# Four convolution-like layers on one core: channel and pixel axes innermost in the sampled tables, the scan stage spread over 12 sample tiles instead of 16, and six dense groups in the last image

## The chip, the cores and the metric

The kernel runs on one core of a Trainium2 chip. The metric is the device time in microseconds of one execution. It is 29501.22 us before the change (median of 3 runs, 29493.23 to 29503.09). The engines are named as in the profile: PE is TensorE, DVE VectorE, ACT ScalarE, POOL GpSimd, SP SyncE.

## What is computed

The input is 4 images of 256 channels and 64 x 64 pixels in fp32. Four layers follow each other, each as `x = x + layer(groupnorm(x))`:

- Layer 0: a Mamba block on four slices of 64 (2 x 32) channels: a causal convolution of 4 taps, a selective scan over the 4096 pixels with 16 states a channel, a gate, and a projection of all 256 channels.
- Layer 1: deformable convolution of the DCNv3 kind. Each pixel has 16 groups of 16 channels and 9 taps a group, so 144 points. For each point an offset gives a place between four pixels of the projected image:

```python
samp = v00 * (wx0 * wy0 * m00) + v01 * (wx1 * wy0 * m01) + v10 * (wx0 * wy1 * m10) + v11 * (wx1 * wy1 * m11)
out = jnp.sum(samp * mk[..., None], axis=3)     # over the 9 taps of a group
```

- Layer 2: a deformable convolution with 9 points a pixel for all channels together.
- Layer 3: shifted-window attention, 8 heads, windows of 8 x 8.

The change touches layer 1 and what runs beside it.

## The kernel before

**Phases.** `norm_phase`, then `scan_phase` "first" (layer 0's scan of image 0) and `finish_phase` "finish" (its projection, and the tables of layer 1). Then three times `both_phase` (both0 to both2): it samples image b for layer 1, and beside it scans and finishes image b + 1. Then `sample_phase` "last" samples image 3 alone, with nothing beside it. `repad_phase`, `table_phase`, `deform_phase` and `attention_phase` follow and are not touched.

**A sample tile** is 128 pixels, one a partition; an image has `TILES` = 32. Of a tile, `prepare` (lines 1099, 1200, 1274) makes offsets, the softmax of the mask, positions, the index of each of the 144 points (line 893) and the four corner weights (line 902). POOL then gathers one point of all pixels with each instruction (line 1081): four corners of 16 channels, 256 bytes a pixel, into `quads[:, j]`, of which there are two by turns. For tile t POOL waits until its index is written (line 1072) and until the tile two before it, which used the same buffer, is summed (line 1075). `combine` (line 1299) waits for the gathers, multiplies `quads` by the weights (line 1309), sums 36 products for each channel of a group (line 1313), and PE projects the result. In each `unit`, `prepare` of the next tile comes first, then `combine` of this one.

**Dense tiles.** For the last `groups` of the 16 groups (4 of them, `DENSE_GROUPS`) nothing is gathered in tiles from `FIRST_DENSE` on: 108 gathers stay. The image lies in SBUF as 256 blocks of 5 x 5 pixels (`SPOTS` = 25), a block a partition in two chunks, split into three bf16 parts (`begin`, lines 1223 and 1323, from staged fp32 rows). For each point PE measures the distance to each block (line 1150), ACT makes a one-hot row of it (line 1245), and six matmuls of 400 columns fetch the block (line 1158, `fetch`). DVE multiplies its 400 values by the weights of the 25 pixels (line 1380) and, after three points (a round: `TRIPLE`), sums 1200 products to 16 channels (line 1385). So 4 groups are 36 points and 12 rounds a tile. The buffers for products and weights lie in the part of `quads` that isn't gathered. `features` (line 1337) makes block numbers and pixel weights for the next tile.

**A both phase** has two halves, in an order that is the same on every engine. In the scan stage (`SCAN_ROUNDS` = 2 loops) an engine runs two scan units and then one sample unit, eight times a loop: 32 scan units beside 16 full tiles. A scan unit is 512 pixels of 64 channels, 16 states, each with a drive, a scan and a read on DVE (lines 676, 683, 690); it ends with `yout` on line 701. In the dense half the finish of the next image runs beside the other 16 tiles: `project(k)` ahead of eight of them, `spread(k)` ahead of eight. `spread` makes the depthwise convolution and the table that the next image's gathers read: PE computes 128 rows with four corners (lines 1587, 1589), DVE copies two corners (line 1707) and ACT two (line 1630), and SP stores them; the last `spread` also makes the blocks, 50 spots in four tiles (lines 1567, 1645, 1710).

The layout of a group in the table is (corner, channel), 4 x 16 words; that of a block is (pixel, channel), 25 x 16 words; a reduce over corners or pixels therefore reads every 16th word.

## Time and profile before

| | |
|---|---|
| median of 3 runs | 29501.22 us |
| the profiled execution | 29472.77 us, span 29471.0 us |
| norm, first scan | 0 to 2583 us |
| finish of image 0 | 2583 to 3300 us |
| both0, both1, both2 | 3300 to about 20450 us |
| both0: scan stage, dense half | last reduces end at 6562.9 and at 9064.5 us |
| last image | to 25021.8 us |
| repad, table2, deform, attention | to 29471 us |

The profile is one execution taken by the hardware profiler. Busy time is given for each engine. PE's granted clock is given as a share of its full speed. "Idle before" is the time that an engine stood still ahead of an instruction, put down to what ended it. Records of buffers that exist twice carry one name, and both0, both1 and both2 share the names that begin with `both`.

### The profile page before, as it was taken

How to read it: one execution, taken by the hardware profiler on the slowest of the kernel's cores; microseconds unless marked ns; L12 is line 12 of the kernel's file. 1: busy time of each engine (PE TensorE's matmuls, PEld its weight loads, DVE VectorE, ACT ScalarE, POOL GpSimd, SP SyncE). 2: the span in 40 equal slices, each digit the busy share in tenths (PEclk: the TensorE clock that was granted, in tenths of full speed). 3: DMA queues.
4: the chain of work that ended last, by engine and by line, in shares of the span. 5: the costliest groups of instructions: out<-in, count | busy, mean ns of one | idle time of the engine just before them, and what ended most of it. 6: DMA issues, size and time to landing. Idle time of an engine off the chain costs nothing. (4 is left out here: it accounts for less than half of the span.)

```text
span 29471.0 us, 220066 instructions
## 1 busy us (share of the span) xinstructions
PE 16598.5 (56%) x61800; PEld 8418.1 (29%) x61800; DVE 17996.1 (61%) x24740; ACT 7801.9 (26%) x13852; POOL 16965.6 (58%) x16720
## 2 busy tenths in 40 slices
PE   4666755545575455446744554576444333588766
PEld 1222411112332111123411112233222111488733
DVE  5775367666555666665566676555555555388745
ACT  3442133322112333211133332111111111233333
POOL 0000277777765777777567777775777777155400
PEclk7776566667666666676666666766677666699989
DMA  1000111111111111111111111111111111788711
GB/s 49 5 4 27 41 29 30 30 34 41 42 42 29 29 30 30 38 39 44 38 30 30 29 30 42 39 43 37 29 28 28 28 28 32 254 299 299 259 34 28
DMA packets 1186765, 1676.55 MB, mean 57 GB/s; under 512 B 406800, under 2 KB 694088, under 8 KB 1183244
## 3 DMA queue, kind: packets, MB, share of 16 engines
q0 software_dynamic: 663552, 1114.66, 14.9%
q1 hardware_dynamic: 446348, 426.51, 4.8%
q10 hardware_dynamic: 76032, 125.86, 1.1%
q8 instruction: 328, 5.37, 0.1%
q14 instruction: 505, 4.14, 0.0%
HBM read 1371.54 MB, written 294.28 MB: 57 GB/s over the span
## 5 line engine op out<-in xcount | busy, mean ns | idle before, releaser
L1081 POOL DMA_INDIRECT both_sample_quads<-table,both_sample_index x12096 | 12310.0, 1018 | 4318.3 <-issue 4149.0
L1081 POOL DMA_INDIRECT last_quads<-table,last_index x3456 | 3480.0, 1007 | 1077.0 <-issue 1052.9
L1158 PE MATMUL both_sample_ps_dense<-both_sample_parts,both_sample_hot 128*128 128x400 bf16 x10368 | 2109.6, 343 | 598.7 <-DVE both_sample_quads L1380 598.7
L1123 PE MATMUL both_sample_ps_both<-both_sample_ident,both_sample_y 128*128 128x128 f32 x192 | 66.1, 448 | 3775.3 <-DVE both_sample_y L1313 3775.3
L505 PE MATMUL both_scan_ps_y<-both_scan_read,both_scan_ident 128*128 128x512 f32 x3072 | 2141.5, 787 | 45.4 <-DVE both_scan_read L690 45.4
L1067 POOL MEMSET both_sample_ones<- 1x128 f32 x3 | 0.6, 194 | 3673.6 <-POOLq L57 3673.6
L2055 POOL DMA_INDIRECT deform_quads<-table,deform_index x1152 | 1144.4, 993 | 1683.6 <-issue 1096.0
L683 DVE TENSOR_TENSOR_SCAN both_scan_state<-both_scan_decay,both_scan_carry,both_scan_drive 128x512 f32<-128x512 f32 x1344 | 1720.3, 1280 | 282.6 <-DVE both_scan_drive L676 220.9
L497 PE MATMUL both_scan_ps_c<-both_scan_split,both_scan_pick 96*128 96x512 bf16 x1536 | 741.1, 483 | 1816.3 <-DVE both_scan_read L690 1814.7
L2201 DVE SCALAR_TENSOR_TENSOR deform_cols<-deform_quads,deform_weight,deform_cols 128x256 f32<-128x256 f32 x3456 | 1506.0, 482 | 350.0 <-ACT deform_cols L2133 304.4
L1158 PE MATMUL last_ps_dense<-last_parts,last_hot 128*128 128x400 bf16 x6912 | 1409.0, 343 | 405.6 <-DVE last_quads L1380 405.5
L676 DVE TENSOR_TENSOR both_scan_drive<-both_scan_dtx,both_scan_drive 128x512 f32<-128x512 f32 x1536 | 1059.8, 690 | 857.4 <-PE both_scan_drive L497 849.5
L1309 DVE TENSOR_TENSOR both_sample_quads<-both_sample_quads,both_sample_weight 128x9216 f32<-128x9216 f32 (+1 forms) x96 | 822.9, 8572 | 1102.3 <-DMA both_sample_quads<-table,both_sample_index 1096.3
L1158 PEld LDWEIGHTS both_sample_ps_dense<-both_sample_parts,both_sample_hot 128*128 128x128 bf16 x10368 | 992.5, 100 | 1536.3 <-DVE both_sample_quads L1380 831.4
L1313 DVE TENSOR_REDUCE both_sample_y<-both_sample_quads 128x256 f32<-128x9216 f32 (+1 forms) x96 | 1304.9, 13593 | 3.3
L1385 DVE TENSOR_REDUCE both_sample_quads<-both_sample_quads 128x16 f32<-128x1200 f32 x576 | 1250.5, 2171 | 19.8
L1380 DVE TENSOR_TENSOR both_sample_quads<-both_sample_ps_dense,both_sample_quads 128x400 f32<-128x400 f32 x1728 | 933.2, 567 | 480.9 <-PE both_sample_ps_dense L1158 479.3
L2100 PE MATMUL deform_ps_out<-deform_turned,deform_weights 128*128 128x128 f32 x9216 | 1175.0, 284 | 5.8 <-ACT deform_turned L2148 5.5
L1245 ACT ACTIVATE both_sample_hot<-both_sample_ps_both,both_sample_nearest 128x384 bf16<-128x384 f32 x1152 | 667.5, 579 | 1807.4 <-PE both_sample_ps_both L1150 1807.4
L2100 PEld LDWEIGHTS deform_ps_out<-deform_turned,deform_weights 128*128 128x128 f32 x9216 | 1130.7, 201 | 11.1 <-issue 10.4
L1216 ACT ACTIVATE both_sample_y_turned<-both_sample_ps_both 128x256 f32<-128x256 f32 x96 | 36.8, 383 | 4132.8 <-PE both_sample_ps_both L1123 4132.8
L1123 PEld LDWEIGHTS both_sample_ps_both<-both_sample_ident,both_sample_y 128*128 128x128 f32 x192 | 27.7, 203 | 3843.4 <-DVE both_sample_y L1313 3843.4
(495 smaller groups left out, 34303.7 us busy)
## 6 DMA issues: line engine op xcount, KB each, us to landing
both_sample_quads<-table,both_sample_index POOLq DMA_INDIRECT x12096
table<-table_quads ACTq DMA_DIRECT2D x144, 512.0 KB, 3.1
table<-both_finish_room SPq DMA_DIRECT2D x108, 512.0 KB, 2.7
last_quads<-table,last_index POOLq DMA_INDIRECT x3456, 2.4
deform_win<-padded SPq DMA_DIRECT2D x128, 264.0 KB, 7.0
table_win<-padded SPq DMA_DIRECT2D x144, 195.0 KB, 2.6
padded<-repad_padded SPq DMA_DIRECT2D x4, 4675.0 KB, 14.1
table<-finish_room SPq DMA_DIRECT2D x36, 512.0 KB, 2.6
```

The lines of the kernel that those rows point to most:

```text
L505: last = nc.tensor.matmul(ps_y[:, b, :], ident[:, :], read[:, n % 2, b * BANK:(b + 1) * BANK], start=n == 0, stop=n == STATES - 1)
L676: nc.vector.tensor_tensor(drive[:, i, :], dtx[:, j, :], drive[:, i, :], ALU.mult).then_inc(drive_ready, 1)
L683: nc.vector.tensor_tensor_scan(state[:, i, :], decay[:, n % DA_SLOTS, :], drive[:, i, :], carry[:, n:n + 1] if c else 0.0, ALU.mult, ALU.a ...
L1081: pool.indirect_dma_start(out=smp.quads[:, j, n * size:(n + 1) * size], out_offset=None, in_=table, in_offset=bass.IndirectOffsetOnAxis(ap ...
L1158: last = nc.tensor.matmul(dense.ps[u % 2][:, 0:SPOTS * GC], dense.hot[:, k % 2, c, i * P:(i + 1) * P], dense.parts[:, c, k // TRIPLE, part ...
L1309: chain.link(nc.vector.tensor_tensor(quads.rearrange("p (m c) -> p m c", c=GC), quads.rearrange("p (m c) -> p m c", c=GC), smp.weight[:, j ...
L1313: nc.vector.tensor_reduce(near.rearrange("p (g c) -> p g c", c=GC), quads.rearrange("p (g m c) -> p g c m", m=TAPS * CORNERS, c=GC), AX.X, ...
L1380: nc.vector.tensor_tensor(dense.product(k % 2)[:, i].rearrange("p (e c) -> p e c", c=GC), dense.ps[u % 2][:, 0:SPOTS * GC].rearrange("p (e ...
L1385: nc.vector.tensor_reduce(dense.partial[:, k, :], dense.product(k % 2).rearrange("p t (e c) -> p c (t e)", c=GC), AX.X, ALU.add).then_inc( ...
L2055: pool.indirect_dma_start(out=smp.quads[:, j, n * quad:(n + 1) * quad], out_offset=None, in_=table, in_offset=bass.IndirectOffsetOnAxis(ap ...
L2100: last = nc.tensor.matmul(ps_out[j][:, o, 0:P], weight[:, k, o * P:(o + 1) * P], turned[:, k, :], start=k == 0, stop=k == BLOCKS - 1)
L2201: last = nc.vector.scalar_tensor_tensor(out=cols[:, j, tap, :], in0=smp.quads[:, j, at:at + C], scalar=smp.weight[:, j, tap, corner:corner ...
```

## The change

The order of axes changes in the two tables: a group of the gather table becomes (channel, corner), a block of the dense parts (channel, pixel). Products keep that order, and both reduces sum over the innermost axes. The copies that fill the table and the parts therefore write with a step. In a both phase the scan stage takes 12 sample tiles: each of its two loops has six, after 3, 3, 2, 3, 3 and 2 scan units. The other 20 tiles are dense: eight with `project`, eight with `spread`, four with nothing beside them. In the last image six groups are dense, so 90 points are gathered and 54 points (18 rounds) go through matmuls; its blocks, made in both2, have 96 words a spot instead of 64, in six spot tiles.

```diff
--- before.py
+++ after.py
@@ -923,8 +923,11 @@
 ROUNDS = TILES // ROUND
 
 
-DENSE_GROUPS = (4, 4, 4, 4)
-FIRST_DENSE = (TILES // 2, TILES // 2, TILES // 2, 0)
+SCAN_TILES = 12
+SCAN_ROUNDS = 2
+SCAN_UNITS = (3, 3, 2, 3, 3, 2)
+DENSE_GROUPS = (4, 4, 4, 6)
+FIRST_DENSE = (SCAN_TILES, SCAN_TILES, SCAN_TILES, 0)
 
 
 class Dense:
@@ -964,7 +967,7 @@
         return self.staging(self.block_words).rearrange("p (e g c) -> p g e c", g=self.groups, c=GC)
 
     def part_view(self, c, part):
-        return self.parts[:, c, :, part, :].rearrange("p g (e c) -> p g e c", c=GC)
+        return self.parts[:, c, :, part, :].rearrange("p g (c e) -> p g e c", c=GC)
 
     def product(self, j):
         return self.spare[:, j, 0:TRIPLE * SPOTS * GC].rearrange("p (t m) -> p t m", t=TRIPLE)
@@ -1057,10 +1060,10 @@
                 sp.wait_ge(split_done, c + 1)
                 sp.dma_start(dense.staging(dense.block_words), dense.blocks[c * P:(c + 1) * P, :]).then_inc(staged, 16)
 
-        def unit(r, c, last_round, dense_now, dense_next):
-            if not (last_round and c >= ROUND - 2):
-                sp.wait_ge(out_ready, r * ROUND + c + 3)
-                load(r * ROUND + c + 2, c % 2)
+        def unit(r, per, c, left, dense_now, dense_next):
+            if left >= 2:
+                sp.wait_ge(out_ready, r * per + c + 3)
+                load(r * per + c + 2, c % 2)
         return None, begin, unit, None
 
     def gpsimd(pool):
...
@@ -1307,11 +1310,10 @@
             dve.wait_ge(gathered[j], 16 * points)
             quads = smp.quads[:, j, 0:points * CORNERS * GC]
             chain.link(nc.vector.tensor_tensor(
-                quads.rearrange("p (m c) -> p m c", c=GC), quads.rearrange("p (m c) -> p m c", c=GC),
-                smp.weight[:, j, 0:points].rearrange("p n k -> p (n k)").unsqueeze(2).broadcast_to((P, points * CORNERS, GC)),
-                ALU.mult))
+                quads.rearrange("p (n c k) -> p n c k", c=GC, k=CORNERS), quads.rearrange("p (n c k) -> p n c k", c=GC, k=CORNERS),
+                smp.weight[:, j, 0:points].unsqueeze(2).broadcast_to((P, points, GC, CORNERS)), ALU.mult))
             nc.vector.tensor_reduce(near.rearrange("p (g c) -> p g c", c=GC),
-                                    quads.rearrange("p (g m c) -> p g c m", m=TAPS * CORNERS, c=GC), AX.X,
+                                    quads.rearrange("p (g t c k) -> p g c t k", t=TAPS, c=GC, k=CORNERS), AX.XY,
                                     ALU.add).then_inc(y_ready, 1)
             dve.wait_ge(product_ready, n)
             dve.wait_ge(stored[j], fills * 16)
@@ -1377,24 +1379,24 @@
                 for i in range(TRIPLE):
                     u = k * TRIPLE + i
                     dve.wait_ge(dense_ready, place(d, k) * TRIPLE + i + 1)
-                    nc.vector.tensor_tensor(dense.product(k % 2)[:, i].rearrange("p (e c) -> p e c", c=GC),
-                                            dense.ps[u % 2][:, 0:SPOTS * GC].rearrange("p (e c) -> p e c", c=GC),
-                                            dense.weight[:, u, :].unsqueeze(2).broadcast_to((P, SPOTS, GC)),
+                    nc.vector.tensor_tensor(dense.product(k % 2)[:, i].rearrange("p (c e) -> p c e", c=GC),
+                                            dense.ps[u % 2][:, 0:SPOTS * GC].rearrange("p (c e) -> p c e", c=GC),
+                                            dense.weight[:, u, :].unsqueeze(1).broadcast_to((P, GC, SPOTS)),
                                             ALU.mult).then_inc(multiplied, 1)
                 dve.wait_ge(multiplied, place(d, k + 1) * TRIPLE + 2)
                 nc.vector.tensor_reduce(dense.partial[:, k, :],
-                                        dense.product(k % 2).rearrange("p t (e c) -> p c (t e)", c=GC), AX.X,
+                                        dense.product(k % 2).rearrange("p t (c e) -> p c t e", c=GC), AX.XY,
                                         ALU.add).then_inc(reduced, 1)
 
         prepare(1, 0, 1)
 
-        def unit(r, c, last_round, dense_now, dense_next):
-            n = r * ROUND + c + 1
-            if not (last_round and c == ROUND - 1):
-                prepare(n + 1, 1 - c % 2, r * (ROUND // 2) + (c + 1) // 2 + 1)
+        def unit(r, per, c, left, dense_now, dense_next):
+            n = r * per + c + 1
+            if left:
+                prepare(n + 1, 1 - c % 2, r * (per // 2) + (c + 1) // 2 + 1)
             if dense_now:
                 sample_blocks(n)
-            combine(n, c % 2, r * (ROUND // 2) + c // 2 + 1, sparse if dense_now else POINTS,
+            combine(n, c % 2, r * (per // 2) + c // 2 + 1, sparse if dense_now else POINTS,
                     n - first if dense_now else None)
             if dense_next:
                 features(n + 1)
@@ -1447,7 +1449,7 @@
     gn = GroupNorm(s, "gn", consts[:, 1, :], ps_norm[:, 0, 0:2 * HALVES].rearrange("p (a h) -> p a h", h=HALVES))
     ps_quads = [ps.rearrange("p a (k c) -> p (a k) c", c=C) for ps in (ps_norm[:, :, :], ps_proj[:, :, :])]
 
-    dst = [quads[:, j, :].rearrange("p (g k c) -> p k g c", g=GROUPS, k=CORNERS) for j in range(2)]
+    dst = [quads[:, j, :].rearrange("p (g c k) -> p k g c", g=GROUPS, k=CORNERS) for j in range(2)]
     src = [ps_quads[j].rearrange("p k (g c) -> p k g c", g=GROUPS) for j in range(2)]
 
     def grid(h):
@@ -1802,7 +1804,8 @@
                 if restart is not None:
                     restart()
                 for c in range(ROUND):
-                    unit(r, c, last_round, True, not (last_round and c == ROUND - 1))
+                    left = ROUND - 1 - c if last_round else ROUND
+                    unit(r, ROUND, c, left, True, left > 0)
 
             if isinstance(dense, tuple):
                 begin, features = dense
@@ -1837,9 +1840,6 @@
             gpsimd_of(pool)
 
 
-SCAN_ROUNDS = ROUNDS // 2
-
-
 def both_phase(nc, name, scan, finish, sample):
 
 
@@ -1864,14 +1864,16 @@
             sample_restart, dense, sample_unit, sample_end = sample_part
 
             with eng.Fori(0, SCAN_ROUNDS) as r:
-                for c in range(ROUND):
-                    if c == 0 and sample_restart is not None:
-                        sample_restart()
-                    for u in range(2 * c, 2 * c + 2):
+                if sample_restart is not None:
+                    sample_restart()
+                u = 0
+                for c, units in enumerate(SCAN_UNITS):
+                    for _ in range(units):
                         if u % SCANS == 0 and scan_restart is not None:
                             scan_restart()
                         scan_unit(r * 2 + u // SCANS, u % SCANS, False)
-                    sample_unit(r, c, False, False, False)
+                        u += 1
+                    sample_unit(r, len(SCAN_UNITS), c, TILES, False, False)
             if scan_end is not None:
                 scan_end()
             if sample_restart is not None:
@@ -1879,16 +1881,19 @@
             if isinstance(dense, tuple):
                 begin, features = dense
                 begin()
-                features(SCAN_ROUNDS * ROUND + 1)
+                features(SCAN_TILES + 1)
             else:
                 dense()
-            for r, part in ((SCAN_ROUNDS, project), (SCAN_ROUNDS + 1, spread)):
-                if sample_restart is not None and r > SCAN_ROUNDS:
+            for c in range(SCAN_TILES, TILES):
+                k = c - SCAN_TILES
+                if k and k % CHUNKS == 0 and sample_restart is not None:
                     sample_restart()
-                for c in range(ROUND):
-                    last = r == ROUNDS - 1 and c == ROUND - 1
-                    part(c)
-                    sample_unit(r, c, r == ROUNDS - 1, True, not last)
+                if k < CHUNKS:
+                    project(k)
+                elif k < 2 * CHUNKS:
+                    spread(k - CHUNKS)
+                left = TILES - 1 - c
+                sample_unit(0, 0, c, left, True, left > 0)
             for end in (finish_end, sample_end):
                 if end is not None:
                     end()
```

## Rows read from the trace of the kernel before

**Rows 1.** Page, part 1: busy us, share of the span, instructions

```profile
PE 16598.5 (56%) x61800; PEld 8418.1 (29%) x61800; DVE 17996.1 (61%) x24740; ACT 7801.9 (26%) x13852; POOL 16965.6 (58%) x16720
```

**Rows 2.** Line 1313 by stretch: count, ns min/median/max, first and last start us

```profile
L1313 DVE TENSOR_REDUCE both_sample_y<-both_sample_quads x16: 15511/15514/15516, 3645.8 to 6547.4; 128x256 f32<-128x9216 f32 x16
...
L1313 DVE TENSOR_REDUCE both_sample_y<-both_sample_quads x8: 11672/11672/11673, 7868.6 to 9052.8; 128x192 f32<-128x6912 f32 x8
...
L1313 DVE TENSOR_REDUCE both_sample_y<-both_sample_quads x6: 11672/11672/11673, 8034.2 to 8860.5; 128x192 f32<-128x6912 f32 x6
...
L1313 DVE TENSOR_REDUCE last_y<-last_quads x32: 11671/11673/11674, 20617.9 to 25010.1; 128x192 f32<-128x6912 f32 x32
```

**Rows 3.** Groups (busy us, mean ns | idle before, releaser): both0; last image

```profile
L1309 DVE TENSOR_TENSOR both_sample_quads<-both_sample_quads,both_sample_weight 128x9216 f32<-128x9216 f32 x16 | 156.5, 9780 | 276.1 <-DMA both_sample_quads<-table,both_sample_index 276.1
...
L1309 DVE TENSOR_TENSOR both_sample_quads<-both_sample_quads,both_sample_weight 128x6912 f32<-128x6912 f32 x16 | 117.9, 7366 | 93.6 <-DMA both_sample_quads<-table,both_sample_index 91.7 <-DVE both_sample_y L1303 1.9
...
L1309 DVE TENSOR_TENSOR last_quads<-last_quads,last_weight 128x6912 f32<-128x6912 f32 x31 | 228.8, 7381 | 1204.8 <-DMA last_quads<-table,last_index 1204.8
```

**Rows 4.** Groups, POOL, 15 tiles of the scan stage of both0

```profile
L1081 POOL DMA_INDIRECT both_sample_quads<-table,both_sample_index x2161 | 2199.7, 1018 | 703.1 <-issue 703.1
```

**Rows 5.** Line 1309: first and last start, scan stage and eight project tiles

```profile
L1309 DVE TENSOR_TENSOR both_sample_quads<-both_sample_quads,both_sample_weight x16: 9757/9774/9817, 3636.0 to 6537.5; 128x9216 f32<-128x9216 f32 x16
...
L1309 DVE TENSOR_TENSOR both_sample_quads<-both_sample_quads,both_sample_weight x8: 7358/7359/7430, 6708.0 to 7685.8; 128x6912 f32<-128x6912 f32 x8
```

**Rows 6.** Groups, DVE: both0 and attention, mean ns of one

```profile
L1385 DVE TENSOR_REDUCE both_sample_quads<-both_sample_quads 128x16 f32<-128x1200 f32 x192 | 416.8, 2171 | 6.6
...
L2509 DVE TENSOR_REDUCE attention_top<-attention_logit 128x8 f32<-128x512 f32 x128 | 87.8, 686 | 4.4
...
L902 DVE TENSOR_TENSOR both_sample_weight<-both_sample_scaled_y,both_sample_part 128x288 f32<-128x288 f32 x64 | 37.9, 673 | 1.1
...
L898 DVE TENSOR_TENSOR both_sample_scaled_y<-both_sample_part,both_sample_mask 128x288 f32<-128x288 f32 x32 | 14.7, 460 | 1.1
```

**Rows 7.** Timeline, DVE, one dense round: start us, us

```profile
21229.15 1.04 DVE L1380 TENSOR_TENSOR last_quads<-last_ps_dense,last_quads 128x400 f32<-128x400 f32 x2
...
21231.00 0.57 DVE L1380 TENSOR_TENSOR last_quads<-last_ps_dense,last_quads 128x400 f32<-128x400 f32 x1 [0.80 <-PE last_ps_dense L1158]
...
21233.70 1.04 DVE L1380 TENSOR_TENSOR last_quads<-last_ps_dense,last_quads 128x400 f32<-128x400 f32 x2
```

**Rows 8.** Timeline, PE: six matmuls before the second round, and later

```profile
21219.73 2.20 PE L1158 MATMUL last_ps_dense<-last_parts,last_hot 128*128 128x400 bf16 x6
...
21229.77 1.19 PE L1158 MATMUL last_ps_dense<-last_parts,last_hot 128*128 128x400 bf16 x6 [1.00 <-DVE last_quads L1380]
```

**Rows 9.** Line 701, end of a scan unit: first scan, then both0

```profile
L701 DVE SCALAR_TENSOR_TENSOR first_yout<-first_xnc,first_col,first_ps_stage x32: 737/739/741, 552.8 to 2573.7; 64x512 f32<-64x512 f32 x32
...
L701 DVE SCALAR_TENSOR_TENSOR both_scan_yout<-both_scan_xnc,both_scan_col,both_scan_ps_stage x32: 737/739/741, 3517.5 to 6502.3; 64x512 f32<-64x512 f32 x32
```

**Rows 10.** Timeline, DVE and POOL around a multiply; a gather in the last image

```profile
5167.42 0.31 DVE L893 TENSOR_TENSOR both_sample_index<-both_sample_place,both_sample_group 128x144 uint32<-128x144 f32 x1
...
5182.66 9.80 DVE L1309 TENSOR_TENSOR both_sample_quads<-both_sample_quads,both_sample_weight 128x9216 f32<-128x9216 f32 x1 [12.39 <-DMA both_sample_quads<-table,both_sample_index]
...
5183.91 9.37 POOL L1081 DMA_INDIRECT both_sample_quads<-table,both_sample_index  x1 [0.30 <-issue]
...
21220.09 1.18 POOL L1081 DMA_INDIRECT last_quads<-table,last_index  x1 [0.30 <-issue]
```

**Rows 11.** Timeline, DVE, in a spread tile: last table copy, first dense multiply

```profile
8449.15 0.69 DVE L1707 COPY both_finish_room<-both_finish_ps_norm 128x512 f32<-128x512 f32 x1 [11.92 <-PE both_finish_ps_norm L1589]
...
8467.03 0.58 DVE L1380 TENSOR_TENSOR both_sample_quads<-both_sample_ps_dense,both_sample_quads 128x400 f32<-128x400 f32 x1
```

**Rows 12.** Groups, DVE, last tile of both0, copies of spots

```profile
L1710 DVE COPY both_finish_room<-both_finish_ps_proj 128x512 f32<-128x512 f32 x2 | 1.4, 692 | 44.4 <-PEq L1571 44.4
```

**Rows 13.** Windows, one dense loop: us, busy by engine, granted clock, DMA

```profile
21225.00:21279.00 54.00, 39.84 (x224) 20.93 (x224) 43.97 (x48) 11.60 (x20) 40.78 (x44) 1.00 0.15 27
```

14 lines of the change are left out of this document (7 added, 7 removed).

## The prediction

> **What bounds the kernel now.** I read the page first, then the reduce of line 1313 by stretch (it ends every sample tile, so two of them are a tile apart), then what its multiply on line 1309 waited for, the gathers, and one round of a dense loop.
>
> The page gives DVE 61%, POOL 58%, PE 56% of the span [rows 1]: no engine is full, each stage has its own limit. In an image's scan stage 16 reduces run from 3645.8 to 6547.4, 193.4 us a tile [rows 2], and the multiplies waited 276.1 us for gathers [rows 3]: POOL is the bound, with 144 gathers at 1.34 us from start to start ((2199.7 + 703.1) / 2161) [rows 4]. The last image goes at (25010.1 - 20617.9) / 31 = 141.7 us a tile [rows 2], 1204.8 / 31 = 38.9 of it waiting for gathers [rows 3]: POOL again; DVE's own chain is 102.8. In the dense half of the other images eight tiles with `project` take 977.8 us from first multiply to last [rows 5], of which 91.7 are such waits [rows 3], so a chain of 126.6; tiles with `spread` go at 165.3 [rows 2] without them: there the bound is the chain of DVE and PE.
>
> **The reduces read in order.** Line 1385 takes each next element 16 words on, 2171 ns for 1200 [rows 6]; line 1313 takes 15.51 us for 9216 and 11.67 for 6912 [rows 2]: 1.69 ns an element. A reduce that reads neighbours takes 686 ns for 512 [rows 6], and the multiply grows by (9780 - 7366) / 2304 = 1.05 ns an element [rows 3], so 1.05 and a fixed 0.15 us. By that 1200 cost 1.41 us (-0.76), 9216 9.8 (-5.7), 6912 7.4 (-4.3), 5760 6.2. The new inner runs are 4 and 25 words long, which no row shows; the ends are 1.05 and 1.69, and I take 1.05, since most steps go to a neighbour. The multiplies move the same elements, so nothing is taken for them.
>
> The Trainium skill, "Vector Engine (DVE) Microarchitecture Reference", Measured stream behaviour on trn2, asks for runs of two or more neighbouring words from an 8-byte boundary and gives 1.30 against 1.05 for pairs on an odd word. Runs of 25 begin on an odd word every second time; the second rival is what that would do here.
>
> One round is 4.55 us (21229.15 to 21233.70): two multiplies, 0.80 of waiting for the third fetch, its multiply, the reduce of 2.17 [rows 7]. PE waits 1.00 of it for a multiply [rows 8]. With the reduce 0.76 shorter the round is 3.79 and PE's wait 0.24; PE is late next. Twelve rounds give -9.1, with the reduce over the sparse groups -13.4 a dense tile.
>
> **The scan in 12 tiles.** A scan unit alone takes (2573.7 - 552.8) / 31 = 65.2 us. Beside sampling, 31 distances between units sum to 2984.8 [rows 9]; less 31 x 65.2 and 15/16 of the waits of 276.1, the 15 sample parts between them are 47.0 each, now 41.3. A tile with three units is 195.6 + 41.3 = 236.9 of DVE's time and hides its gathers. A pair would be 171.7, but a new wait appears: POOL may begin a fill only when its index is written, and `prepare` runs behind the scan units. The index of the next tile is written at 5167.42 [rows 10]; the multiply of this one could start at 5182.66 less its wait of 12.39, 3 us later. Until now POOL was still busy then and the wait was hidden. From now on every fill starts there, takes 193, and behind it comes the pair with 172: it waits about 20, and a pair tile stays at 193. First tile: 3517.5 + 130.4 + 27.8 (last unit to reduce, 6502.3 to 6547.4, less its wait of 17.3) + 9.8 = 3685.5; then 7 x 236.9 + 4 x 193: the stage ends at 6116, not 6563: **-447**. Without the late index it would be -532. Queued on SP, a tile's loads stand behind three units' waits, not two; they are for two tiles on.
>
> **Twenty dense tiles, not 16.** In the first eight POOL stays the bound: it has eight fills back to back, 6537.5 to 7685.8 = 1148 [rows 5], and the chain (161 + 7 x 113) is shorter, so the shorter reduces there buy nothing: **+1**. `spread` tiles keep the chain as their bound: 175.4 (7693.2 to 7868.6) becomes 162.4, six of 165.3 become 152.3, the one with the spots 192.3 becomes 196.5, since it is now not the last and contains a `prepare` (8449.15 to 8467.03 without the copy, 17.2) [rows 11]: 1273 for 1360, **-87**. Four plain tiles follow with nothing of a finish in them. Their first index is written 12 rounds and 3 us before the previous multiply, so four fills of 142 start 63 us early: 522 us with latency, **+522**. An image: -447 + 1 - 87 + 522 = -11, three **-32**. So the trade of tiles eats nearly all that the shorter reduces give: POOL gives up 36 x 4 gathers an image, but in the scan stage DVE takes over before that is collected.
>
> **Costs of the order.** Line 902 writes 4 words apart, 673 ns, its neighbour 898 with as many elements 460 [rows 6]: +0.74 ns an element. The table copies now write so, +0.4 us each, but DVE waits 11.92 for PE before such a copy [rows 11]; only a tile's last shows (in the 1273); uncovered it would be 14 an image. Splitting the blocks (`begin`) writes and reads 25 apart, eight operations of 1600 elements, 0 to 20 us, taken at 10 by the same price: in the first dense tile, hidden behind the fills.
>
> The Trainium skill, "SBUF — State Buffer", Door 1: The DMA port swizzle, says that an fp32 stride of up to 4 is free in a 16-byte line; by it the copies would cost nothing. Line 902 says otherwise, and either way the sum moves under 12 us.
>
> **Six groups in the last image.** 90 gathers for 108. One gather in each fill lasts as long as DVE's multiply (9.37 in the scan stage [rows 10] beside 9.78 [rows 3]), so the others are (141.7 - 7.4) / 107 = 1.255 apart, and a fill of 90 takes 89 x 1.255 + 6.2 = 117.9. The index comes early here, the fills run back to back. DVE: 102.8 - 54.6 + 18 x 3.79 - 1.2 - 5.5 (fewer sparse words) + 1.2 (wider features) = 110.9: POOL stays the bound by 7. The first fill ends at 20587.9, 31 more and 12.4 make 24255 for 25021.8: **-766**. The larger `begin` delays the first tile only, and no fill waits for that. Blocks for it are made in both2: 50 spots of 96 columns, not 64; DVE waits 44.4 for two of four such tiles [rows 12]; 0 to half of 89 more, taken at **+16**.
>
> **Sum**: -32 - 766 + 16 = -782. The profiled span is 29471.0, its execution 29472.8, 28 under the median 29501.2; from the median **28720**.
>
> **Rivals.**
> 1. Forecast, 0.72. A fill is known to 1.5 us, 16 of them an image, T to 1: 28,600 to 28,830.
> 2. Runs of 25 at half the penalty, 0.08: round 4.2, an image +23, last chain 118: 28,830. At the full penalty, 0.05: round 4.55, last chain 125: 29,100. For: no row shows a broken run; against: 24 steps of 25 go to a neighbour.
> 3. The order brings nothing at all, 0.06: T 47, +123 an image, last chain 128 (-419): 29,470, no change.
> 4. Gathers at 1.48 us as in [rows 10], start to start, beside 54 multiplies a tile, 0.03: fill 139, last image -85: 29,400.
> 5. **Slower**, 0.04: TensorE at its lower level through the dense loops. The granted clock is 1.00 (2.4 GHz) in the loop of 21225 to 21279 [rows 13], and six matmuls take 1.19; before it (1.2 GHz) 2.20 [rows 8]. A round would be 6.9, the last image's tile 167, other images +370: 31,380. It decides from a round of 5.0, where all gains are used up. For: half as much more one-hot work a tile; against: the clock has risen inside each loop, and the new ones are denser.
> The rest, 0.02, is something unseen.
>
> **Numbers.** 28,560 to 29,120 holds 1 and 2, 0.85. A measurement here can tell 0.2% (59 us) from no change. Rivals 1, 2, 4 and half of the rest are faster, 3 is the same: faster 0.89, same 0.06, slower 0.05.
>
> **What would show it.** In the scan stage reduces of 9.8 us, 237, 237 and 193 apart, waits before line 1309 in every third tile alone; 1200 in 1.4 us; `spread` at 152; four plain tiles over 500; last image at 118 with 7 us of wait. Wrong: pair tiles at 172 (-80 an image), line 1385 above 1.6, a last tile above 121.

## The result, and the profile after

The changed kernel takes **28734.65 us** (median of 4 runs, 28713.87 to 28740.93), beside 29499.62 us of the kernel before on the same chip: a ratio of 0.974, 95% interval 0.9723 to 0.9757. The forecast was 28720.

The profiled execution took 28,713.9 us, the shortest of the four; all sums by stage below are of its trace. The page, part 1 (busy us, share of the span, instructions); it answers [rows 1]:

```profile
PE 17836.2 (62%) x68628; PEld 9065.6 (32%) x68628; DVE 17696.0 (62%) x26254; ACT 8411.0 (29%) x14586; POOL 16030.7 (56%) x15712
```

POOL has 935 us less (the gathers given up), PE 1238 us more (the one-hot matmuls). The shares tell little again; the stages do. The sparse reduce (of the gathered products) is on line 1315 now. By stretch, as in [rows 2]: scan stage, `project` tiles, `spread` tiles and plain tiles of the first image, and the last image (count, ns min/median/max, first and last start in us):

```profile
L1315 DVE TENSOR_REDUCE both_sample_y<-both_sample_quads x12: 9752/9753/9754, 3675.1 to 6109.5; 128x256 f32<-128x9216 f32 x12
...
L1315 DVE TENSOR_REDUCE both_sample_y<-both_sample_quads x8: 7353/7353/7353, 6298.3 to 7267.8; 128x192 f32<-128x6912 f32 x8
...
L1315 DVE TENSOR_REDUCE both_sample_y<-both_sample_quads x8: 7352/7353/7354, 7430.7 to 8516.3; 128x192 f32<-128x6912 f32 x8
...
L1315 DVE TENSOR_REDUCE both_sample_y<-both_sample_quads x4: 7353/7353/7353, 8613.2 to 9040.6; 128x192 f32<-128x6912 f32 x4
...
L1315 DVE TENSOR_REDUCE last_y<-last_quads x32: 6152/6153/6154, 20634.4 to 24262.5; 128x160 f32<-128x5760 f32 x32
```

Each stage ends with its last reduce. The scan stage ends at 6109.5 + 9.75 = 6119.3 (forecast 6116), the `project` tiles 1156 us later (1143), the `spread` tiles 1248 us after that (1273), the plain ones another 524 us (522), at 9048.0. Before the change this image ended at 9064.5 [rows 2]: 16.6 us gained. The next two changed by -13.0 and +2.8, the last image takes 3867.1 us for 4593.5, and what follows 5.7 us less. -16.6 - 13.0 + 2.8 - 726.4 - 5.7 = -758.9, and the spans differ by 29471.0 - 28712.1 = 758.9.

The groups of DVE (busy us, mean ns of one, idle before and what ended it), which answer [rows 3] and [rows 6]: scan stage; dense stage of the same image; last image.

```profile
L1312 DVE TENSOR_TENSOR both_sample_quads<-both_sample_quads,both_sample_weight 128x9216 f32<-128x9216 f32 x12 | 117.2, 9766 | 89.8 <-DMA both_sample_quads<-table,both_sample_index 88.2 <-DVE both_sample_weight L902 1.6
...
L1387 DVE TENSOR_REDUCE both_sample_quads<-both_sample_quads 128x16 f32<-128x1200 f32 x240 | 336.7, 1403 | 8.3
...
L1312 DVE TENSOR_TENSOR last_quads<-last_quads,last_weight 128x5760 f32<-128x5760 f32 x31 | 191.3, 6171 | 208.9 <-DMA last_quads<-table,last_index 208.0 <-DVE last_y L1306 0.9
```

Every reduce goes at the rate of neighbours: 1403 ns for 1200 words (was 2171 [rows 6]), 9753 for 9216, 7353 for 6912, and the multiplies keep theirs. In the scan stage DVE still waits for gathers, 88.2 us in 12 tiles, and in the last image 208 / 31 = 6.7 us a tile.

Where the 88.2 us are, the timeline of DVE shows (start us, us, idle before in brackets), one tile of three scan units and the pair behind it:

```profile
4565.72 0.31 DVE L893 TENSOR_TENSOR both_sample_index<-both_sample_place,both_sample_group 128x144 uint32<-128x144 f32 x1
4568.76 9.76 DVE L1312 TENSOR_TENSOR both_sample_quads<-both_sample_quads,both_sample_weight 128x9216 f32<-128x9216 f32 x1 [0.19 <-DVE both_sample_weight L902]
...
4761.74 9.82 DVE L1312 TENSOR_TENSOR both_sample_quads<-both_sample_quads,both_sample_weight 128x9216 f32<-128x9216 f32 x1 [22.97 <-DMA both_sample_quads<-table,both_sample_index]
```

and of POOL, the first gather of the fill that this index releases:

```profile
4567.14 1.04 POOL L1084 DMA_INDIRECT both_sample_quads<-table,both_sample_index  x1 [45.74 <-issue]
```

POOL had stood still for 45.74 us and starts 1.4 us after the index. The fill lasts to 4761.7; DVE had the pair's work done 23 us earlier.

### The profile page after: what moved, and what is told of

The parts are those of the page before. It is cut to its first block and busy times, and to the rows that moved or that the text cites. A ratio compares the mean times of both kernels' runs of the same rounds, so it can differ in the third digit from the quotient of the medians.

```text
span 28712.1 us, 236999 instructions
## 1 busy us (share of the span) xinstructions
PE 17836.2 (62%) x68628; PEld 9065.6 (32%) x68628; DVE 17696.0 (62%) x26254; ACT 8411.0 (29%) x14586; POOL 16030.7 (56%) x15712
## 5 line engine op out<-in xcount | busy, mean ns | idle before, releaser
L1084 POOL DMA_INDIRECT both_sample_quads<-table,both_sample_index x11664 | 11907.7, 1021 | 5017.9 <-issue 4791.9
L1084 POOL DMA_INDIRECT last_quads<-table,last_index x2880 | 2935.4, 1019 | 902.0 <-issue 877.8
L1161 PE MATMUL both_sample_ps_dense<-both_sample_parts,both_sample_hot 128*128 128x400 bf16 x12960 | 2638.5, 343 | 248.1 <-DVE both_sample_quads L1382 248.1
L1161 PE MATMUL last_ps_dense<-last_parts,last_hot 128*128 128x400 bf16 x10368 | 2087.4, 340 | 186.1 <-DVE last_quads L1382 186.1
L1161 PEld LDWEIGHTS both_sample_ps_dense<-both_sample_parts,both_sample_hot 128*128 128x128 bf16 x12960 | 1241.0, 100 | 1421.0 <-DVE both_sample_quads L1382 537.4
L1312 DVE TENSOR_TENSOR both_sample_quads<-both_sample_quads,both_sample_weight 128x6912 f32<-128x6912 f32 (+1 forms) x96 | 793.8, 8268 | 1311.5 <-DMA both_sample_quads<-table,both_sample_index 1301.2
L1382 DVE TENSOR_TENSOR both_sample_quads<-both_sample_ps_dense,both_sample_quads 128x400 f32<-128x400 f32 x2160 | 1167.9, 568 | 612.4 <-PE both_sample_ps_dense L1161 610.4
L1161 PEld LDWEIGHTS last_ps_dense<-last_parts,last_hot 128*128 128x128 bf16 x10368 | 984.2, 99 | 1102.8 <-DVE last_quads L1382 416.2
L1382 DVE TENSOR_TENSOR last_quads<-last_ps_dense,last_quads 128x400 f32<-128x400 f32 x1728 | 933.8, 568 | 480.9 <-PE last_ps_dense L1161 474.1
L601 ACT ACTIVATE both_scan_decay<-both_scan_dt,both_scan_a_neg 128x512 f32<-128x512 f32 x1536 | 1075.0, 713 | 136.2 <-DVE both_sample_out L1321 105.8
```

The lines of the kernel that those rows point to most:

```text
L601: nc.scalar.activation(decay[:, n % DA_SLOTS, :], dt[:, c % 2, :], ACT.Exp, scale=a_neg[:, n:n + 1]).then_inc(decay_ready, 1)
L1084: pool.indirect_dma_start(out=smp.quads[:, j, n * size:(n + 1) * size], out_offset=None, in_=table, in_offset=bass.IndirectOffsetOnAxis(ap ...
L1161: last = nc.tensor.matmul(dense.ps[u % 2][:, 0:SPOTS * GC], dense.hot[:, k % 2, c, i * P:(i + 1) * P], dense.parts[:, c, k // TRIPLE, part ...
L1312: chain.link(nc.vector.tensor_tensor(quads.rearrange("p (n c k) -> p n c k", c=GC, k=CORNERS), quads.rearrange("p (n c k) -> p n c k", c=G ...
L1382: nc.vector.tensor_tensor(dense.product(k % 2)[:, i].rearrange("p (c e) -> p c e", c=GC), dense.ps[u % 2][:, 0:SPOTS * GC].rearrange("p (c ...
```

## The experiments

All ratios are to the kernel before, timed on the same chip in the same rounds. The runs are from several chips, on which the kernel before took 29,499 to 29,515 us, and an interval is about 95 us wide: differences of a few tens of us between two of these kernels rest on the stages of the traces, not on the times. "Order new" is that of both tables; a diff below shows the main lines of an edit.

| kernel | scan tiles | order | groups, last image | us | ratio, 95% interval |
|---|---|---|---|---|---|
| before | 16 | old | 4 | 29,499 to 29,515 | 1 |
| changed | 12 | new | 6 | 28,735 | 0.974 (0.9723 to 0.9757) |
| order alone | 16 | new | 4 | 29,191 | 0.9898 (0.9882 to 0.9915) |
| six groups alone | 16 | old | 6 | 29,068 | 0.9849 (0.9833 to 0.9866) |
| order undone | 12 | old | 6 | 29,420 | 0.9969 (0.9956 to 0.9981) |
| table's order undone | 12 | blocks new | 6 | 28,958 | 0.9815 (0.9799 to 0.9831) |
| blocks' order undone | 12 | table new | 6 | 29,133 | 0.9875 (0.9858 to 0.9891) |
| **tiles undone** | 16 | new | 6 | 28,461 | 0.9643 (0.9627 to 0.9659) |
| early index | 12 | new | 6 | 28,489 | 0.9655 (0.9639 to 0.9671) |
| spread tiles apart | 12 | new | 6 | 28,564 | 0.9682 (0.9666 to 0.9698) |
| splits in sequence | 12 | new | 6 | 28,703 | 0.9733 (0.9717 to 0.9749) |
| those three | 12 | new | 6 | 28,217 | 0.9569 (0.9553 to 0.9585) |
| **those three** | 14 | new | 6 | **28,008** | 0.9495 (0.9479 to 0.9511) |
| early index and splits | 16 | new | 6 | 28,453 | 0.9645 (0.9629 to 0.9661) |

**1. Sixteen scan tiles again.**

```diff
-SCAN_TILES = 12
-SCAN_UNITS = (3, 3, 2, 3, 3, 2)
+SCAN_TILES = 16
+SCAN_UNITS = (2,) * 8
```

> The changed kernel with 16 tiles beside the scan again, two scan units a tile; the order of the tables and the six groups stay. My theory: with the reduces in order a scan tile of two units has 172 us of VectorE work and is bound by GpSimd's fill of 193.4 us, a tile of three units costs 236.9 us, and a dense tile costs 142.7; taking four tiles out of the scan stage therefore brings nothing, since the third unit (65.2 us) is paid in full where only 21 us of wait were free. Sixteen tiles: scan stage 3114 us instead of 2653 us, dense stage 2406 instead of 2944, an image 77 us shorter, so about 28,505 us (28,440 to 28,570), faster than both kernels. Rival: the change's gain in an image comes from having fewer full fills of 144 points (four fills of 193.4 less, four of 142.7 more, 203 us an image); then 16 tiles are slower than the changed kernel, up to 29,340 us. At no effect: 28,735 us.

Measured 28,461: the tile count of the change costs 274 us; without it the images are 89.7, 86.2 and 85.4 us shorter. In the scan stage every tile waits for POOL's gathers; the group of the multiply, 15 of its tiles:

```profile
L1312 DVE TENSOR_TENSOR both_sample_quads<-both_sample_quads,both_sample_weight 128x9216 f32<-128x9216 f32 x15 | 146.4, 9761 | 305.1 <-DMA both_sample_quads<-table,both_sample_index 305.1
```

305.1 / 15 = 20.3 us of waiting a tile, for 276.1 / 16 = 17.3 before [rows 3], and the stage ends at 6557.6 us for 6562.9: the shorter reduce brings it 5 us. A third scan unit costs 65.2 us of DVE's time where 20 were free.

**2. The early index.** `prepare` of the next tile goes behind the first scan unit, on every engine; the rest of the sample unit stays.

```diff
-                    for _ in range(units):
+                    for i in range(units):
+                        if i == 1:
+                            sample_unit(r, len(SCAN_UNITS), c, TILES, False, False, 1)
...
-                    sample_unit(r, len(SCAN_UNITS), c, TILES, False, False)
+                    sample_unit(r, len(SCAN_UNITS), c, TILES, False, False, 2)
```

> The changed kernel, with the preparation of the next tile (which writes the index that GpSimd's fill waits for) put behind the first scan unit of a tile instead of behind its last, on every engine. My theory: the waits of 21 to 23 us in every third scan tile stand there because GpSimd starts that fill only when the index is written, behind three scan units; with an early index the three-unit tiles keep 237 us, the two-unit tiles fall from 193 to 172 us, an image is 75 to 86 us shorter: 28,490 us (28,450 to 28,560). Rival: GpSimd's fill of 193 us is the bound of these tiles whenever it starts, or the scan units slow down because the preparation now cuts into their pipeline: two-unit tiles stay at 193 us, 28,735 us or, at 5 us a scan unit lost (96 of them), 29,200 us.

Measured 28,489. The reduces and the multiplies of the scan stage:

```profile
L1319 DVE TENSOR_REDUCE both_sample_y<-both_sample_quads x12: 9752/9753/9753, 3672.3 to 6039.2; 128x256 f32<-128x9216 f32 x12
...
L1316 DVE TENSOR_TENSOR both_sample_quads<-both_sample_quads,both_sample_weight 128x9216 f32<-128x9216 f32 x12 | 116.9, 9743 | 0.0
```

No tile waits any more; the stage is DVE's alone and 70.3 us shorter, pairs at 172.5 to 174, tiles of three at 237 to 240. The rival is out: POOL can do such a fill in time, if it is let go in time.

**3. Order and groups, one by one.** The kernel before with six groups alone, and the changed kernel with both orders undone (the edits of part 4 together, but with the splits looped as in the kernel before).

```diff
-DENSE_GROUPS = (4, 4, 4, 4)
+DENSE_GROUPS = (4, 4, 4, 6)
```

> The kernel before with six groups by one-hot matmuls in the last image, nothing else changed. My theory: GpSimd's fill falls to 118 us a tile, but VectorE's chain with 18 rounds of 4.55 us takes its place at 128 to 130 us: 31 tiles by 12.5 to 14.3 us less, 29,060 to 29,110 us. Rival: the fill sets the tile with the old order too, at 118.6 us: 31 tiles by 23.7 us, 28,765 us. By a second rival the one-hot rounds bring nothing: 29,500 us.

> The changed kernel with both orders undone (channels innermost in the corners' table and in the blocks), 12 scan tiles and six groups kept. My theory: the reduces go back to 1.57 us (1200 elements: 2.2 us), a round to 4.55 us; the scan stage grows by some 46 us, a dense tile of a plain kind by about 9 us where it is bound by VectorE, an image by 122 to 140 us, and a tile of the last image goes from 118.6 us (GpSimd's fill) to 128 to 130 us (VectorE's chain of 18 rounds), 32 of them some 300 to 365 us: 29,400 to 29,520 us, so that 12 tiles and six groups without the order bring next to nothing over the kernel before (29,500). Rival: counts of tiles and groups carry the gain, the order is hidden under GpSimd's fills: 28,735 to 28,850 us.

Measured 29,068 and 29,420. Both have the same last image, its reduce of 9.75 us each 128 us after the last, and no wait for gathers (six groups alone):

```profile
L1313 DVE TENSOR_REDUCE last_y<-last_quads x32: 9752/9753/9755, 20654.9 to 24615.7; 128x160 f32<-128x5760 f32 x32
...
L1309 DVE TENSOR_TENSOR last_quads<-last_quads,last_weight 128x5760 f32<-128x5760 f32 x31 | 190.9, 6158 | 5.9 <-DVE last_y L1303 5.9
```

(24615.7 - 20654.9) / 31 = 127.8 us; the wait of 38.9 us for gathers [rows 3] is gone, DVE's chain is the bound. The complement is the order without the groups: 16 scan tiles as in part 1, and

```diff
-DENSE_GROUPS = (4, 4, 4, 6)
+DENSE_GROUPS = (4, 4, 4, 4)
```

> The kernel before with the order of both tables alone: 16 scan tiles, four groups in every image. The four kernels timed so far give the share of the last part by difference. My theory: in the images the order removes VectorE's time only where VectorE is late (the spread tiles, 165.3 to 152.6 us, and the last reduces), so an image takes 5595 us as with 16 tiles and six groups, and the last image stays at GpSimd's fill of 142.3 us with VectorE waiting some 60 us a tile: 32 tiles by 142.3 - 118.8 = 23.5 us more than with 16 tiles and six groups (28,461), 29,210 us (29,150 to 29,270). The parts then aren't additive: order alone about -300, six groups alone -447, both -1054. Rival: the parts are additive, the order is worth the same 607 us with four groups as with six, 28,910 us.

Measured 29,191. Its last image:

```profile
L1315 DVE TENSOR_REDUCE last_y<-last_quads x32: 7352/7353/7353, 20315.7 to 24729.7; 128x192 f32<-128x6912 f32 x32
...
L1312 DVE TENSOR_TENSOR last_quads<-last_quads,last_weight 128x6912 f32<-128x6912 f32 x31 | 228.6, 7376 | 1636.6 <-DMA last_quads<-table,last_index 1636.6
```

142.4 us a tile, 52.8 of it waiting: with four groups the faster DVE buys the last image nothing. Order alone is -308, six groups alone -447, both -1054: 299 us belong to neither. By the traces they lie in the last image: it takes 4593.5 us before, 4621.3 with the order alone (28 more), 4158.9 with six groups alone and 3870.5 with both, which is 316 less than the two effects added. With four groups POOL is the bound and hides the order; with six it is DVE, and the order takes the tile from 127.8 to 117.2 us.

**4. One order undone at a time.** The table's, with its multiply back to words in a row:

```diff
-                                    quads.rearrange("p (g t c k) -> p g c t k", t=TAPS, c=GC, k=CORNERS), AX.XY,
+                                    quads.rearrange("p (g m c) -> p g c m", m=TAPS * CORNERS, c=GC), AX.X,
...
-    dst = [quads[:, j, :].rearrange("p (g c k) -> p k g c", g=GROUPS, k=CORNERS) for j in range(2)]
+    dst = [quads[:, j, :].rearrange("p (g k c) -> p k g c", g=GROUPS, k=CORNERS) for j in range(2)]
```

> The changed kernel with the order of the corners' table undone (channels innermost), the blocks' order, 12 tiles and six groups kept. My theory, by the durations of the changed kernel: the sparse reduce is 5.7 us longer in a scan tile and 4.3 us in a dense one; in scan tiles of three units and in the spread tiles that lies on VectorE's chain, in the others GpSimd's fill hides it: 78 to 84 us an image; in the last image VectorE's chain is 114 us and stays under the fill of 118.8 us, so nothing: 28,975 us (28,930 to 29,010). Rival: the sparse reduce carries the order's gain in the last image too, 3.7 us in each of 32 tiles: 29,090 us.

The blocks', with its multiply back to words in a row, and the splits looped over channels first:

```diff
-        return self.parts[:, c, :, part, :].rearrange("p g (c e) -> p g e c", c=GC)
+        return self.parts[:, c, :, part, :].rearrange("p g (e c) -> p g c e", c=GC)
...
-                                        dense.product(k % 2).rearrange("p t (c e) -> p c t e", c=GC), AX.XY,
+                                        dense.product(k % 2).rearrange("p t (e c) -> p c (t e)", c=GC), AX.X,
```

> The changed kernel with the order of the blocks undone (channels innermost), the table's order, 12 tiles and six groups kept; and the splits at the beginning of the dense half loop so that they write bf16 elements with a step of 16 (32 bytes) where the changed kernel has a step of 25 (50 bytes) and the turned one none. My theory on the time: a round is 4.55 us again; eight spread tiles an image are 9 us longer, 64 us an image, and a tile of the last image is set by VectorE's chain of 124.7 us instead of the fill of 118.8: 28,735 + 192 + 190 = 29,117 us (29,060 to 29,170). On the splits: if any step in the bf16 writes costs, ScalarE's two take about 7.4 us each as with 25; if it is a step that is no whole number of 4-byte words, they take about 2.9 us as with none. I expect the first.

Measured 28,958 (+223 over the changed kernel) and 29,133 (+398). The table's order gives nothing in the last image, the blocks' order sets its bound:

```profile
L1312 DVE TENSOR_TENSOR last_quads<-last_quads,last_weight 128x5760 f32<-128x5760 f32 x32 | 197.3, 6164 | 87.5 <-DMA last_quads<-table,last_index 84.5 <-DVE last_y L1306 2.9
```

with the table's old order (2.6 us of waiting a tile, tile at 117.1), and with the blocks' old order

```profile
L1312 DVE TENSOR_TENSOR last_quads<-last_quads,last_weight 128x5760 f32<-128x5760 f32 x32 | 197.1, 6158 | 6.2 <-DVE last_y L1306 6.2
```

no wait for gathers and 124.2 us a tile, near the 125 that the second rival had given for a full penalty.

**5. The splits in `begin`.** The same views, looped over in the order of the parts:

```diff
-        return self.staging(self.block_words).rearrange("p (e g c) -> p g e c", g=self.groups, c=GC)
+        return self.staging(self.block_words).rearrange("p (e g c) -> p g c e", g=self.groups, c=GC)
...
-        return self.parts[:, c, :, part, :].rearrange("p g (c e) -> p g e c", c=GC)
+        return self.parts[:, c, :, part, :].rearrange("p g (c e) -> p g c e", c=GC)
```

> The changed kernel, with the loop of the splits at the beginning of the dense half turned: they read the staged blocks with a step and write the bf16 parts one behind the other, instead of reading in sequence and writing with a step of 25 elements (50 bytes). The same values. My theory: the step in the bf16 writes is what makes them 4.6 ns an element (7449 ns for 1600); with the step in the fp32 reads alone they cost at most the 1.8 times of the table's copies, 2.0 to 3.5 us each, some 60 us of VectorE's chain less 25 in an image; of these some 18 us an image are on the path (the first dense tile took 186 us where GpSimd's fill allows 161), and none in the last image, whose tiles are set by GpSimd's fills from the second on: 28,680 us (28,640 to 28,730). Rival: the cost is that of any step of this size, on the reading or the writing side: 7.4 us again, 28,735 us.

Groups around the first dense tile of the first image: in the kernel before,

```profile
L1226 ACT ACTIVATE both_sample_parts<-both_sample_quads 128x1600 bf16<-128x1600 f32 x2 | 3.1, 1536 | 21.4 <-DMA both_sample_quads<-blocks 21.4
L1333 DVE TENSOR_TENSOR both_sample_parts<-both_sample_quads,both_sample_parts 128x1600 bf16<-128x1600 f32 x2 | 3.6, 1825 | 3.2 <-ACT both_sample_parts L1228 3.2
```

in the changed kernel,

```profile
L1229 ACT ACTIVATE both_sample_parts<-both_sample_quads 128x1600 bf16<-128x1600 f32 x2 | 14.9, 7449 | 26.9 <-DMA both_sample_quads<-blocks 26.9
L1335 DVE TENSOR_TENSOR both_sample_parts<-both_sample_quads,both_sample_parts 128x1600 bf16<-128x1600 f32 x2 | 14.8, 7404 | 15.0 <-ACT both_sample_parts L1231 15.0
```

with the loop turned,

```profile
L1229 ACT ACTIVATE both_sample_parts<-both_sample_quads 128x1600 bf16<-128x1600 f32 x2 | 5.8, 2888 | 21.7 <-DMA both_sample_quads<-blocks 21.7
L1335 DVE TENSOR_TENSOR both_sample_parts<-both_sample_quads,both_sample_parts 128x1600 bf16<-128x1600 f32 x2 | 5.7, 2854 | 5.9 <-ACT both_sample_parts L1231 5.9
```

and with the blocks' old order, written with a step of 16 (the kernel of part 4):

```profile
L1229 ACT ACTIVATE both_sample_parts<-both_sample_quads 128x1600 bf16<-128x1600 f32 x2 | 14.0, 7004 | 26.0 <-DMA both_sample_quads<-blocks 26.0
L1335 DVE TENSOR_TENSOR both_sample_parts<-both_sample_quads,both_sample_parts 128x1600 bf16<-128x1600 f32 x2 | 14.0, 7003 | 14.1 <-ACT both_sample_parts L1231 14.1
```

The first two pairs of lines read alike (runs of 16 words) and differ in the writes; so do the last two (reads 256 bytes apart). So it is the step in the bf16 writes, be it 32 or 50 bytes, on both engines. The first dense tile fell from 186.4 to 160.3 us, but the second rose from 113 to 135, since the fills behind it came only 5 us earlier: 6, 5 and 9 us an image, and 5 in the last, where I had expected 18 and 0. The time, 28,703 us, lies inside the range I gave, but its 31 us less than the changed kernel are not clear of the noise (the intervals of the two ratios overlap); the effect is read from the traces.

**6. Spread tiles apart.**

```diff
-                elif k < 2 * CHUNKS:
-                    spread(k - CHUNKS)
+                elif k in SPREAD_AT:
+                    spread(SPREAD_AT.index(k))
```

with `SPREAD_AT = (8, 9, 11, 12, 14, 15, 17, 18)`.

> The changed kernel, with a plain tile put behind each two spread tiles instead of four plain ones at the end of the dense half (spread in slots 8, 9, 11, 12, 14, 15, 17 and 18 of 20). My theory: a spread tile is bound by VectorE at 152.6 us, a plain one has 97 us of VectorE work and waits 45 us for the fill of 142.3 us; three of them together have 402 us of VectorE work beside 427 us of fills, so alternating, all run at the fill's 142.3 us: eight times 10 us less, less the run-out, 69 us an image, 28,530 us (28,490 to 28,600). Rival: the spread tiles are not bound by VectorE's own work but by its chain with TensorE and ScalarE, which a neighbour doesn't shorten: 28,735 us.

Measured 28,564. The last 12 tiles of the first image, before their multiplies: the changed kernel, then this one.

```profile
L1312 DVE TENSOR_TENSOR both_sample_quads<-both_sample_quads,both_sample_weight 128x6912 f32<-128x6912 f32 x12 | 88.3, 7359 | 177.7 <-DMA both_sample_quads<-table,both_sample_index 176.2 <-DVE both_sample_y L1306 1.5
```

```profile
L1313 DVE TENSOR_TENSOR both_sample_quads<-both_sample_quads,both_sample_weight 128x6912 f32<-128x6912 f32 x12 | 88.5, 7374 | 124.5 <-DMA both_sample_quads<-table,both_sample_index 122.7 <-DVE both_sample_y L1307 1.9
```

53.5 us of waiting less, and the 12 tiles end 1726.6 instead of 1772.7 us after the `project` tiles. Twelve fills of 142.4 would be 1709: taken together POOL is the bound of these tiles now, as the theory had it (a spread tile still takes 152.7, the plain one behind it 111 to 134), and only the last spread tile (190.7 us in both) still sticks out.

**7. Together, with 12, 14 and 16 tiles.** The edits of 2, 5 and 6; with 16 there is no plain tile, so there it is 2 and 5 alone. For 14, one loop of 14 tiles:

```diff
-SCAN_TILES = 12
-SCAN_ROUNDS = 2
-SCAN_UNITS = (3, 3, 2, 3, 3, 2)
+SCAN_TILES = 14
+SCAN_ROUNDS = 1
+SCAN_UNITS = (3, 2, 2, 2, 3, 2, 2, 3, 2, 2, 2, 3, 2, 2)
...
+SPREAD_AT = (8, 9, 10, 12, 13, 14, 16, 17)
```

> The changed kernel with the early index, the splits written in sequence and the spread tiles apart, at 12 scan tiles. By the durations slot by slot: an image of 5424 to 5453 us, 144 to 155 us less than the changed kernel's 5597; the two waits that are removed lie in different stages, so their gains add (measured alone: 245, 170 and 31 us): 28,735 - 446 = 28,290 us (28,240 to 28,340). Rival: they free the same slack, 28,400 or more.

> All three at once, with 14 tiles beside the scan (3, 2, 2, 2, 3, 2, 2 units, twice): early index, splits written in sequence, spread tiles in slots 8, 9, 10, 12, 13, 14, 16 and 17 of 18. By the durations of the changed kernel, slot by slot: scan tiles of two units are set by fills of 193.4 us, those of three by VectorE's 237 us, of which the early index lets the next fills take up the slack, 14 tiles in 2727 us; the 18 dense tiles then 2600 to 2620 us, at 142.3 us each plus 50 at the start; an image 5331 to 5349 us where the changed kernel has 5597 by the same sum. Three images by 248 to 266 us, the last image unchanged: 27,960 us (27,900 to 28,080). Rival: the parts free the same slack, so that 14 tiles are not better than 16 (28,461) and the sum is 28,400 us.

> The same with 16 scan tiles of two units (no plain tiles, so the spread tiles stand together). All scan tiles are then set by fills of 193.4 us, whatever the index does, and 172 us of VectorE work stand under each: 5502 to 5520 us an image by the durations, as with 16 tiles without the early index: 28,461 less up to 31 us for the splits, 28,440 us (28,400 to 28,480). Then 14 tiles (28,008) are the best of three counts. Rival: the early index brings its 75 us an image here too, 28,230 us.

Measured 28,217, 28,008 and 28,453. Twelve tiles came out 23 us under my range: the parts add, and 73 us more. The first images show where: the eight `project` tiles take 1114 us with both edits, 1142 with the early index alone, 1150 with the splits alone and 1156 with neither: 22 us less than the two gains added, 66 in three images. With an early index POOL is ahead when `begin` runs, nothing hides the splits any more, and their 26 us count in full (1142 to 1114). With 16 tiles the early index does nothing, as every scan tile is a pair under a fill of 193 us. At 14 the scan stage has both kinds of slack mixed (six of ten pairs wait 19 to 28 us, the tiles of three not at all), and an image takes 5430.5 us for the 5674.8 of the changed kernel. This is the best of the versions tried, 2.5% faster than the changed kernel and 5.05% faster than the one before.

## Why the prediction came out, step by step

**Reduces and round: right.** 1403 ns for 1.41 us, and 9753, 7353, 6153 for 9.8, 7.4 and 6.2. A round in the last image, two of its starts on DVE, is 3.77 us for 3.79, with the 0.80 of waiting for the third fetch unchanged:

```profile
21461.86 1.04 DVE L1382 TENSOR_TENSOR last_quads<-last_ps_dense,last_quads 128x400 f32<-128x400 f32 x2
21463.71 0.58 DVE L1382 TENSOR_TENSOR last_quads<-last_ps_dense,last_quads 128x400 f32<-128x400 f32 x1 [0.80 <-PE last_ps_dense L1161]
21464.31 1.40 DVE L1387 TENSOR_REDUCE last_quads<-last_quads 128x16 f32<-128x1200 f32 x1
21465.63 1.05 DVE L1382 TENSOR_TENSOR last_quads<-last_ps_dense,last_quads 128x400 f32<-128x400 f32 x2
```

The Trainium skill, "Vector Engine (DVE) Microarchitecture Reference", Measured stream behaviour on trn2, lets runs of two or more neighbours from an 8-byte boundary go at full rate and charges pairs that start on an odd word. The runs of 25 words here show no such charge: the full rate is 1.05 x 1200 + 150 = 1410 ns, and 1403 were measured. So rival 2 is out.

**Scan stage: right**, -447 forecast, 6119 for 6116, and for the reason given: pairs at 193 with 21 to 23 us of waiting, in every third tile alone, removed by experiment 2. The price given for the late index was 85 us an image; its removal gave 65.5, 81.9 and 84.4.

**`project` tiles: +1 was too little**, they take 14 us more than the 1142 of before, and 11 of them lie in one fill, the one beside `begin`. From its first gather to the first of the next it takes 161.2 us (6098.5 to 6259.8), for 150.1 before (6536.3 to 6686.3), 151.2 with both orders undone and 156.4 with the splits in sequence; in it a gather of 6.60 us lies beside a split of 7.4. So the step that failed is "hidden behind the fills": POOL is the bound there, and the splits lengthened its fill.

**Spread tiles: right in kind**, 152 to 153 us, but the stage took 1248 us for 1273. The last tile is 190.7 instead of 196.5 us, and two tiles took 143 (none in the second image; in the third one of 143, and one of 165 that belongs to the wider spots, below). A spread tile waits for PE's table matmuls, and PE's clock moves. Windows (us, busy by engine, granted clock, DMA) of the same part of two neighbouring spread tiles, 12 us in:

```profile
7450.00:7464.00 14.00, 14.00 (x27) 7.18 (x26) 9.69 (x14) 1.08 (x1) 10.95 (x11) 0.50 0.33 89
7602.00:7616.00 14.00, 13.16 (x47) 7.39 (x47) 10.68 (x15) 2.19 (x2) 10.95 (x11) 0.99 0.35 98
```

At 0.50 (1.2 GHz) PE does 27 matmuls, at 0.99 (2.4 GHz) 47, and that tile is 10 us shorter with the same work on DVE.

**Plain tiles: right**, 524 for 522, and with it the forecast that the trade of tiles eats the images' gain: -27 us in three images where the order alone gives -312.

**Price of the order: right for the copies, wrong for `begin`.** The copies take 1066 ns for 692 and stay hidden behind PE:

```profile
L1709 DVE COPY both_finish_room<-both_finish_ps_norm 128x512 f32<-128x512 f32 x18 | 19.2, 1066 | 158.3 <-PE both_finish_ps_norm L1591 158.2
```

`begin` was bounded at 0 to 20 us; its operations grew by about 2 x (5.9 + 5.9 + 5.6 + 1.1) = 37 us. The bound was drawn from fp32 rows, 4 words apart at most on the writing side, and the writes are bf16, 25 apart: no row bore on that.

**Last image: right in kind, -726 for -766.** One step failed: "the larger `begin` delays the first tile only, and no fill waits for that". The fill beside it did, on DVE and on POOL:

```profile
20476.72 11.08 DVE L1335 TENSOR_TENSOR last_parts<-last_quads,last_parts 128x2400 bf16<-128x2400 f32 x1 [11.14 <-ACT last_parts L1231]
```

```profile
20476.72 0.95 POOL L1084 DMA_INDIRECT last_quads<-table,last_index  x1 [0.30 <-issue]
20477.97 10.13 POOL L1084 DMA_INDIRECT last_quads<-table,last_index  x1 [0.30 <-issue]
20488.40 0.95 POOL L1084 DMA_INDIRECT last_quads<-table,last_index  x1 [0.30 <-issue]
```

The gather lasts about as long as the split, as [rows 10] had shown for the multiply. Two such splits and two subtractions of 4.3 us make the first fill 139.0 us (20441.5 to 20580.5) where a later one takes 118.5; POOL sets the later tiles once DVE has caught up, and so these 20 us reach the end. With the old splits (six groups alone) the first fill is 122.0. With the splits in sequence it is 128.9, but the image ended only 5 us earlier there, as the later fills took 118.8 each. The other 19 are the fill itself, 118.5 us for 117.9, 31 times. The wider spots were taken at +16 and cost 12, at another place than forecast. Six spot tiles make 42 tiles for eight `spread` in place of 40, and the fourth `spread` makes six of them in place of five (six copies on DVE, not five): its tile takes 164.6 us for 152.7 and 152.7 in the two images before, and 164.5 to 165.8 in the other kernels with six groups and both new orders. The last `spread` tile, which makes the spots, takes 186.1 for 185.8 in the second image. The Trainium skill, "Advanced Engine Details and Errata", GPSIMD Details, has GpSimd share a read and a write interface with VectorE and conflict with VectorE instructions that have two SBUF inputs; the trace agrees: beside the splits and multiplies (two inputs) single gathers take up to 10.4 us, and of 661 beside the sparse reduces (one input, 6 to 10 us) none takes over 0.96.

**In sum** the spans differ by 759 us for a forecast of 782: the last image gives 40 less, the three images 11 more, the rest of the kernel 6 more. The mechanisms held but for `begin` and its neighbour fill. That the sum came within 23 us is in part luck: in the three images the `project` tiles give 34 us less than forecast and the `spread` tiles 46 more, of which 29 are the three tiles at 143 us, whose higher clock no term of the forecast has. None of the signs named as wrong appeared; pairs at 172 came only with the early index.

## What to carry to other kernels

Before work is moved from one engine's stage to another's, count per stage which engine is late and by how much: a unit of 65 us in a slack of 20 costs 45. A fill that is released by an index belongs in the count with the place at which the index is written; an early index can be worth more than fewer gathers. A cost "hidden behind a fill" is hidden only as long as that fill is late, and a long operation with two SBUF inputs beside a fill lengthened it in these traces.

## What was not expected of the hardware

- bf16 writes with a long step cost more than fp32 ones here. 1600 elements with a step of 50 bytes take 7449 ns on ACT and 7404 on DVE, with 32 bytes (and 256 on the reading side) 7004 and 7003, in sequence (with the same step on the reading side) 2888 and 2854, and in the kernel before, reading runs of 16 and writing in sequence, 1536 and 1825. A subtraction on DVE (line 1332, splits in sequence) that reads and writes 1600 fp32 words 256 bytes apart took 3276. No run has bf16 and fp32 writes with the same step. The slopes from 1600 to 2400 elements at 50 bytes are (11065 - 7449) / 800 = 4.5 ns an element on ACT and (11074 - 7404) / 800 = 4.6 on DVE. The Trainium skill, "SBUF — State Buffer", Door 1: The DMA port swizzle, lets steps of up to 4 fp32 or 8 bf16 elements go free and charges each new line of 16 bytes; the bf16 steps here lie beyond that and are charged, but fp32 copies with a step of 4 took 1066 ns for 692 too, and the measurement decides.
- TensorE's granted clock stood at 0.99 (2.4 GHz) for 14 us inside table matmuls that otherwise run at 0.50 (1.2 GHz), in three spread tiles of 24 of the changed kernel, and these three are the ones at 143 us. What lets it rise there, no run tells.
